# Layer 1 of a two-layer interaction network: leftover rows as one stacked rounded matmul, two of four K-tiles as three rounded matmuls each, and warming matmuls tied to landed gathers

### Which function is being tuned?

```python
e = stack([tbl_f[ids[:, f]] for f in range(32)], axis=1)   # B=512, F=32, D=32
x0 = prev = e
for W in (filter_0, filter_1):          # (1024, 128), then (4096, 128)
    z = einsum('bhd,bmd->bhmd', x0, prev).reshape(b, h * m, d)
    prev = relu(einsum('bpd,pn->bnd', z, W))
    outs.append(prev)
z = sum(concatenate(outs, axis=1), axis=-1)                # (512, 256)
h = concatenate([z, dense_ctx], axis=1)
h = maximum(h @ W_top1 + b_top1, 0)
h = maximum(h @ W_top2 + b_top2, 0)
y = h @ W_top3
```

### Which lines change?

The 16 leftover rows are computed three times in one 96-row group; ScalarE writes their rounded value to all 96 rows of `few`, VectorE replaces rows 32 to 63 by the rest, and the weights `w_few` have the rounded part in the first 64 rows and the rest in the last 32, so that one rounded matmul gives all three partial products. K-tiles 2 and 3 are split by ScalarE (rounded part) and VectorE (rest), and each is contracted in three rounded matmuls; K-tiles 0 and 1 stay plain. The weights are split once at the start. The order of the products, of the shift DMAs and of the steps changes, and each K-tile has a semaphore of its own. The warming matmuls of the start now wait until the first 24 gathers have landed instead of until 27 have been passed by GpSimd's queue.

```diff
--- before.py
+++ after.py
@@ -55,11 +55,12 @@
 PER_STEP = HG * ED
 UNITS = G * PER_STEP
 J = 5
+FEW = 3 * F
 EARLY = 11
 LATE_TILES = 5
 GATHER_TILES = 8
 WARM = 8
-NEARLY = 5
+NEARLY = 8
 K1T = 3
 
 
@@ -67,8 +68,13 @@
 STAGE = 5
 X_T = 10
 X_REP = 11
-PRODUCT = [16, 18, 20, 22, 24]
-LAYER1 = [18, 20, 22, 24, 26]
+PRODUCT = [20, 22, 16, 18, 14]
+FEW_HI = 15
+FEW_LO = 18
+WHOLE = 2
+Z1_HI = {2: 17, 3: 19}
+Z1_LO = {2: 20, 3: 22}
+LAYER1 = [22, 24, 25, 26, 26]
 CUR1_HI = 27
 CUR1_LO = 28
 SUM1 = 30
@@ -139,6 +145,12 @@
         x_rep = sb("x_rep", [P, COLS])
         rolled = sb("rolled", [P, J, COLS])
         z1 = sb("z1", [P, J, COLS])
+        z1_hi = sb("z1_hi", [P, J - 1 - WHOLE, COLS], F32R)
+        z1_lo = sb("z1_lo", [P, J - 1 - WHOLE, COLS], F32R)
+        w1_hi = sb("w1_hi", [P, J - 1 - WHOLE, N1], F32R)
+        w1_lo = sb("w1_lo", [P, J - 1 - WHOLE, N1], F32R)
+        few = sb("few", [FEW, COLS], F32R)
+        w_few = sb("w_few", [FEW, N1], F32R)
         cur1_hi = sb("cur1_hi", [P, 2, COLS], F32R)
         cur1_lo = sb("cur1_lo", [P, 2, COLS], F32R)
         sum1 = sb("sum1", [P, BLOCKS, COLS])
@@ -284,18 +305,17 @@
 
                 again = not isinstance(tile, int)
                 sp.wait_ge(s_x_rep, tile + 1)
-                for j in range(J - 1):
+                if again:
+                    sp.wait_ge(s_z_few, tile)
+                sp.dma_start(rolled[0:FEW, J - 1], x_rep[F // 2:F // 2 + FEW]).then_inc(
+                    s_rolled[J - 1], 16)
+                for j in (2, 3, 0, 1):
                     if again:
-                        sp.wait_ge(s_z1, J * (tile - 1) + j + 1)
+                        sp.wait_ge(s_z1[j], tile)
                     for q in range(Q):
                         k = Q * j + q
                         sp.dma_start(rolled[F * q:F * (q + 1), j], x_rep[k:k + F]).then_inc(
                             s_rolled[j], 16)
-
-                if again:
-                    sp.wait_ge(s_z1, J * tile)
-                sp.dma_start(rolled[0:3 * F, J - 1], x_rep[F // 2:F // 2 + 3 * F]).then_inc(
-                    s_rolled[J - 1], 16)
 
             shift(1)
             with sp.Fori(2, NT) as tile:
@@ -309,13 +329,13 @@
 
         @block.gpsimd
         def _(pool):
-            def gather(dest, of_ids, fields):
+            def gather(dest, of_ids, fields, landed=s_gather):
 
                 for f in fields:
                     nc.gpsimd.indirect_dma_start(
                         out=dest[:, f, :], out_offset=None, in_=tables[f],
                         in_offset=bass.IndirectOffsetOnAxis(ap=of_ids[:, f:f + 1], axis=0),
-                    ).then_inc(s_gather, 16)
+                    ).then_inc(landed, 16)
 
             def spots(fields, n):
 
@@ -330,7 +350,7 @@
                 pool.wait_ge(s_rows, t)
 
             def move_rows(t):
-                pool.wait_ge(s_gather, 16 * F * (t + 1))
+                pool.wait_ge(s_gather, 16 * (NEARLY + F * t))
                 nc.gpsimd.tensor_copy(rows[:, bass.ds(t, 1)].rearrange("p o f d -> p (o f) d"),
                                       next_rows[:]).then_inc(s_rows, 1)
 
@@ -370,10 +390,10 @@
 
             pool.wait_ge(s_ids, 16)
 
-            gather(rows[:, 0], ids[:, 0], range(F - NEARLY))
-            pool.sem_inc(s_nearly, 1)
+            gather(rows[:, 0], ids[:, 0], range(F - NEARLY), s_nearly)
             gather(rows[:, 0], ids[:, 0], range(F - NEARLY, F))
-            pool.wait_ge(s_gather, 16 * F)
+            pool.wait_ge(s_nearly, 16 * (F - NEARLY))
+            pool.wait_ge(s_gather, 16 * NEARLY)
             pool.sem_inc(s_rows, 1)
             gather(rows[:, 1], ids[:, 1], range(EARLY))
             tile_work(-1, 0)
@@ -381,7 +401,7 @@
             late = spots(range(EARLY, F), LATE_TILES * G)
             for k in range(PER_BLOCK - 2):
                 tile_work(k // 2, k % 2, late[k * G:(k + 1) * G], 1)
-            pool.wait_ge(s_gather, 16 * F * 2)
+            pool.wait_ge(s_gather, 16 * (NEARLY + F))
             pool.sem_inc(s_rows, 1)
 
 
@@ -405,6 +425,9 @@
             for g in range(0, G, 2):
                 nc.scalar.activation(w2_hi[:, g:g + 2], w2[:, g:g + 2], ACT.Copy).then_inc(
                     s_w2_hi, 1)
+            act.wait_ge(s_w1, 1)
+            nc.scalar.activation(w_few[:], w1[0:FEW, J - 1], ACT.Copy).then_inc(s_w_few_hi, 1)
+            nc.scalar.activation(w1_hi[:], w1[:, WHOLE:J - 1], ACT.Copy).then_inc(s_w1_hi, 1)
             act.wait_ge(s_dense_in, DENSE_IN)
             nc.scalar.activation(dense_f[:], dense[:], ACT.Copy).then_inc(s_dense_hi, 1)
             nc.scalar.activation(w_dense_f[:], w_dense[:], ACT.Copy).then_inc(s_dense_hi, 1)
@@ -429,9 +452,26 @@
 
                 act.wait_ge(s_x_t, tile + 1)
                 if due(tile - 1):
-                    act.wait_ge(s_z1, J * tile)
+                    act.wait_ge(s_z_few, tile)
+                    for j in range(J - 1):
+                        act.wait_ge(s_z1[j], tile)
                 dest, x_t = (x_rep, x_bank) if due(tile) else (x_first, first_x_bank)
                 nc.scalar.activation(dest[:], x_t[:], ACT.Copy).then_inc(s_x_rep, 1)
+
+            def few_hi(tile):
+
+                act.wait_ge(s_z_few, tile + 1)
+                if due(tile):
+                    act.wait_ge(s_l1, J * tile)
+                nc.scalar.activation(few[:], z1[0:FEW, J - 1], ACT.Copy).then_inc(s_few_hi, 1)
+
+            def round_z1(tile, j):
+
+                act.wait_ge(s_z1[j], tile + 1)
+                if due(tile):
+                    act.wait_ge(s_l1, J * (tile - 1) + j + 1)
+                nc.scalar.activation(z1_hi[:, j - WHOLE], z1[:, j], ACT.Copy).then_inc(
+                    s_z1_hi[j], 1)
 
             def relu_hi(tile, par):
                 act.wait_ge(s_l1, J * (tile + 1))
@@ -470,6 +510,11 @@
                             copy_scale(tile, its_pair, par)
                         for tile, _, par in layer1_work(pair, p, s, X_REP):
                             copy_x(tile, par)
+                        for tile, _, _ in layer1_work(pair, p, s, FEW_HI):
+                            few_hi(tile)
+                        for j in Z1_HI:
+                            for tile, _, _ in layer1_work(pair, p, s, Z1_HI[j]):
+                                round_z1(tile, j)
                         for tile, _, par in layer1_work(pair, p, s, CUR1_HI):
                             relu_hi(tile, par)
                         if live(2 * pair + p) and s % WAYS == 1:
@@ -514,20 +558,50 @@
             nc.vector.tensor_tensor(w_dense_f[2 * F:], w_dense[2 * F:],
                                     w_dense_f[2 * F:].bitcast(F32), ALU.subtract).then_inc(
                                         s_dense_f, 1)
-            dve.wait_ge(s_zeroed, 4)
+            dve.wait_ge(s_w1_hi, 1)
+            nc.vector.tensor_tensor(w1_lo[:], w1[:, WHOLE:J - 1], w1_hi[:].bitcast(F32),
+                                    ALU.subtract).then_inc(s_w1_lo, 1)
+            dve.wait_ge(s_w_few_hi, 1)
+            nc.vector.tensor_tensor(w_few[2 * F:], w1[2 * F:FEW, J - 1],
+                                    w_few[2 * F:].bitcast(F32), ALU.subtract).then_inc(
+                                        s_w_few, 1)
+            dve.wait_ge(s_zeroed, 3)
 
             def product1(tile, j):
 
-                rows = slice(0, P if j < J - 1 else 3 * F)
+                few_rows = j == J - 1
+                rows = slice(0, FEW if few_rows else P)
                 if due(tile):
                     shifted, x = rolled[rows, j], x_bank[rows]
-                    dve.wait_ge(s_rolled[j], 16 * (Q if j < J - 1 else 1) * tile)
-                    dve.wait_ge(s_l1, J * (tile - 1) + j + 1)
+                    dve.wait_ge(s_rolled[j], 16 * (1 if few_rows else Q) * tile)
+                    if few_rows:
+                        dve.wait_ge(s_few, tile)
+                    elif j < WHOLE:
+                        dve.wait_ge(s_l1, J * (tile - 1) + j + 1)
+                    else:
+                        dve.wait_ge(s_z1_lo[j], tile)
                 else:
                     shifted, x = banks_rolled[j][rows], x_first[rows]
                     dve.wait_ge(s_x_rep, 1)
                     dve.wait_ge(s_first[j], 1)
-                nc.vector.tensor_tensor(z1[rows, j], shifted, x, ALU.mult).then_inc(s_z1, 1)
+                nc.vector.tensor_tensor(z1[rows, j], shifted, x, ALU.mult).then_inc(
+                    s_z_few if few_rows else s_z1[j], 1)
+
+            def take_rest1(tile, j):
+
+                dve.wait_ge(s_z1_hi[j], tile + 1)
+                if due(tile):
+                    dve.wait_ge(s_l1, J * (tile - 1) + j + 1)
+                nc.vector.tensor_tensor(z1_lo[:, j - WHOLE], z1[:, j],
+                                        z1_hi[:, j - WHOLE].bitcast(F32),
+                                        ALU.subtract).then_inc(s_z1_lo[j], 1)
+
+            def few_lo(tile):
+
+                dve.wait_ge(s_few_hi, tile + 1)
```

(48 more changed lines are left out.)

### What does the profiler show before the change?

The page is one execution under the profiler, slowest core; times in us unless marked ns, Lnnn a source line. Parts: engine busy times, 40 slices in busy tenths (PEclk is TensorE's granted clock), DMA queues, the critical chain, the costliest instruction groups (busy, mean ns, idle before and its releaser), DMA issues.

```text
span 951.8 us, 18128 instructions
## 1 busy us (share of the span) xinstructions
PE 908.1 (95%) x3610; PEld 667.8 (70%) x3610; DVE 727.3 (76%) x2358; ACT 640.2 (67%) x2191; POOL 725.2 (76%) x421
## 2 busy tenths in 40 slices
PE   0499999999999999999999999999999999999998
PEld 0167777777777777777777777777777777777774
DVE  4067887778888877888888778888877788888883
ACT  2047777776776777777777777776776777767663
POOL 6668888877888888888988888887866766666661
PEclk9799999999999999999999999999999999999999
DMA  5022211112222111122221111222111111111000
GB/s 192 12 62 55 57 47 41 41 40 53 55 54 55 44 39 40 44 55 54 55 54 41 39 41 47 55 54 55 52 33 39 36 50 52 52 52 47 7 1 0
DMA packets 33574, 45.29 MB, mean 48 GB/s; under 512 B 11057, under 2 KB 13873, under 8 KB 33426
## 3 DMA queue, kind: packets, MB, share of 16 engines
q1 hardware_dynamic: 29458, 42.97, 16.5%
q0 software_dynamic: 4096, 2.11, 1.6%
HBM read 6.43 MB, written 0.00 MB: 7 GB/s over the span
## 4 chain that ended last, share of the span: by engine, by line
PE 92%; POOL 3%; DVE 2%; issue 1%; DMA 0%; ACT 0%; DVEq 0%; POOLq 0%
PE bank L737 25%; PE bank L739 25%; PE bank L738 25%; PE acc L724 14%; POOL rows L315 3%; PE x_bank L686 1%; DVE acc_v L576 1%; PE bank L801 1%; DVE sums L641 0%; PE bank L701 0%; PE bank L780 0%; PE bank L796 0%; DMA rows<-in_tbl,ids_sb 0%; PE bank L807 0%; DMA ids_sb<-in_ids 0%
## 5 line engine op out<-in xcount | busy, mean ns | idle before, releaser
L343 POOL TENSOR_TENSOR acc_p<-acc_p,terms 128x1024 f32<-128x1024 f32 x223 | 535.1, 2399 | 167.8 <-ACT terms L460 165.2
L576 DVE SCALAR_TENSOR_TENSOR acc_v<-bank,scale,acc_v 128x128 f32<-128x128 f32 x1984 | 535.6, 342 | 164.0 <-PE bank L739 163.3
L460 ACT ACTIVATE terms<-bank,scale 128x128 f32<-128x128 f32 x1792 | 488.0, 383 | 226.6 <-PE bank L739 226.5
L737 PE MATMUL bank<-w_hi,cur_hi 128*128 128x512 f32 x1024 | 470.7, 460 | 3.6 <-DVE acc_v L576 2.2
L739 PE MATMUL bank<-w_hi,cur_lo 128*128 128x512 f32 x1024 | 406.3, 397 | 0.0
L738 PE MATMUL bank<-w_lo,cur_hi 128*128 128x512 f32 x1024 | 405.2, 396 | 0.0
L737 PEld LDWEIGHTS bank<-w_hi,cur_hi 128*128 128x128 f32 x1024 | 193.2, 189 | 87.6 <-issue 29.9
L738 PEld LDWEIGHTS bank<-w_lo,cur_hi 128*128 128x128 f32 x1024 | 194.0, 189 | 76.9 <-issue 37.1
L739 PEld LDWEIGHTS bank<-w_hi,cur_lo 128*128 128x128 f32 x1024 | 193.3, 189 | 46.8
L724 PE MATMUL acc<-z,w 128*128 128x512 f32 x320 | 163.0, 592 | 0.6 <-DVE z L530 0.6
L530 DVE TENSOR_TENSOR z<-rolled,x_bank 128x512 f32<-128x512 f32 (+1 forms) x155 | 104.8, 676 | 1.9 <-issue 0.6
(11 more groups left out here) (69 smaller groups left out, 234.3 us busy)
## 6 DMA issues: line engine op xcount, KB each, us to landing
rolled<-x_rep SPq DMA_DIRECT2D x496, 64.0 KB, 2.0
rolled<-x_rep SPq DMA_DIRECT2D x31, 192.0 KB
w<-in_w SPq DMA_DIRECT2D x1, 2048.0 KB, 8.7
rows<-in_tbl,ids_sb POOLq DMA_INDIRECT x64, 2.4
w_top_sb<-in_w_top SPq DMA_DIRECT2D x2, 512.0 KB, 9.2
next_rows<-in_tbl,next_ids POOLq DMA_INDIRECT x64, 2.4
w<-in_w_forth SPq DMA_DIRECT2D x1, 320.0 KB, 3.5
w_back<-in_w_back SPq DMA_DIRECT2D x1, 320.0 KB, 4.1
```

The source lines that it names most:

```text
L343: nc.gpsimd.tensor_tensor(acc4_p[:, par], acc4_p[:, par], terms[:, place], ALU.add).then_inc(s_added_p, 1)
L460: last = nc.scalar.activation(dest[:, c, hh], bank[:, N2 * hh:N2 * (hh + 1)], ACT.Copy, scale=scale[:, par, h, d:d + 1])
L576: nc.vector.scalar_tensor_tensor(out=total, in0=src, scalar=x_h, in1=total, op0=ALU.mult, op1=ALU.add).then_inc(s_added_v, 1)
L737: nc.tensor.matmul(bank[:], hi, w2_hi[:, g], start=True, stop=False)
```

### How fast was the old version?

| | before |
|---|---|
| median time | 954.53 us |
| the profiled execution's own time | 953.59 us |
| its span | 951.8 us |
| TensorE busy | 908.1 us (95%) |
| VectorE busy | 727.3 us (76%) |
| ScalarE busy | 640.2 us (67%) |
| GpSimd busy | 725.2 us (76%) |
| chain of waits, TensorE's share | 92% (layer 2's three matmuls 25% each, layer 1's 14%) |
| mean granted TensorE clock | 0.991 |
| first transpose of tile 0 starts | 46.92 us |
| the five products of tile 0 | 3.08 us from 49.85 us on |

### What did the forecast say?

The prediction took TensorE's matmuls to set the pace: 954.5 us, less 31 us of TensorE work, plus 19 us of stalls and 1 us at the start, gives 943.5 us, range 929 to 956.

### Faster or slower?

Run time went up by 5.9%.

The changed kernel took 1010.77 us (median of 4 runs, 1008.66 to 1013.16), the kernel before 954.65 us beside it: ratio 1.0591, 95% interval 1.0558 to 1.0624. The profiled execution took 1008.66 us.

The account below looks back on a forecast made before the run.

Parts of the forecast that it names:

- I put at 0.65 us like its other 512-column operations: Price of each of VectorE's three new subtractions a tile, taken from its other operations on 512 columns: 0.65 us.
- the sum: The forecast's total: 954.5 - 31 (TensorE work) + 19 (stalls, 0.6 us a tile) + 1 (start) = 943.5 us.
- TensorE's work did fall: Layer-1 matmuls: five plain ones (4.30 us) become two plain and seven rounded (3.33 us), 0.97 us less a tile.
- VectorE's lag was the danger: Steps 14 to 22: VectorE's extras delay the banks TensorE needs; stalls of 0.6 us a tile, 19 us in all.
- the stalls ate most of the gain: Steady tiles: stalls of 0.6 us hand back most of the 0.97 us that TensorE saves a tile.
- one stall behind step 18: Behind step 18 VectorE's lag passes the allowed slack again, by 0.5 us; the plain matmul at 22 brings relief.
- The stall forecast behind step 14: Behind step 14 VectorE's lag was to pass the allowed slack by 0.1 us.
- 2.08 + 1.35 - 2.80: At step 14: VectorE's eight scaled additions (2.08 us) plus sum and small product (1.35), against TensorE's two steps (2.8).
- the 0.85 us allowed: Lag VectorE may have before TensorE waits, as the seventh of eight additions frees the needed bank: some 0.85 us.
- the longer chain through copy and subtraction in the first tile: Start: three subtractions in the first tile's serial products cost about 1.5 us; earlier-ending warming gives back about 0.5 us.
- the strongest way to a slower kernel: VectorE's backlog exceeds the banks' slack by 1.2 us a tile, through slower subtractions or late ScalarE copies: 962 us; slower 0.12.

### Why was the prediction wrong?

The prediction was 943.5 us, range 929 to 956, with 0.83 on faster. Measured were 1010.77 us.

**The main cause.** VectorE's three new subtractions a tile read both inputs from SBUF, and such an instruction waits until GpSimd's running add is over. They take 1.60 us (K-tiles 2 and 3) and 1.22 us (leftover rows) in the mean instead of 0.68 us, which makes VectorE 75 us busier than it would be. It therefore frees the banks of its even steps late, and the time in which TensorE stands waiting for one goes from 2.2 to 61.3 us. With only their first input taken from a PSUM bank (which holds other numbers, so the results are not those of the reference), count, size and places of all instructions staying, they took 0.68 to 0.70 us and the kernel 950.66 us, 60 us less: more than the whole loss of 56 us. With GpSimd's large adds cut to 8 columns and the subtractions left as they are, they took 0.68 us in the median and the kernel 952.64 us.

**The rule behind it.** The Trainium skill, page "SBUF — State Buffer", section "Who interferes with whom", says that a VectorE instruction with two SBUF inputs contends with a GpSimd instruction that reads SBUF, since the second input comes through an interface that the two share; its section "Summary: rules for kernel authors" adds that the second one to issue blocks fully until the first finishes. This case's trace agrees on the wait: a subtraction that met an add with 1.65 us to go took 2.20 us, one that met 0.22 us took 0.77 us, each ending 0.55 us behind the add. Who was issued first, the trace doesn't show (see the last point of this document).

**The step that failed** is "I put at 0.65 us like its other 512-column operations". The size of the instructions was the same, the place of their inputs was not: all the 512-column rows that I took the price from have one input in PSUM (`x_bank`, `acc`). I read the rows by shape, not by operands. Measured were 1.60 and 1.22 us in its place, and stalls of 2.7 us a tile where the sum had 0.6 us. The trace of the kernel before held the warning: one VectorE sum with both inputs in SBUF took 1246 ns there against a median of 415 ns, beside a GpSimd add.

**What held.** TensorE's work did fall: in the changed trace a K-tile's three rounded matmuls start 0.23 us apart. VectorE's lag was the danger, and it is passed on as described, by banks of even steps that come free late: in the tile read from the trace TensorE stood for 1.9 us before 502.66, behind step 18, and for 1.3 us before 510.80, behind step 22. With subtractions of 0.69 us the stalls ate most of the gain, as forecast: a tile took 26.98 us instead of 27.11 us.

**What was mis-sized even so.** For that case the sum said 0.37 us a tile less (0.97 less 0.6), and 0.13 us was measured with the inputs in PSUM; so VectorE's backlog takes back some 0.8 us of 0.97 us. About 0.5 us of it is one stall behind step 18, as forecast. The stall forecast behind step 14 did not come, and the prediction's own terms don't give it: 2.08 + 1.35 - 2.80 is a lag of 0.63 us, within the 0.85 us allowed. Some 0.1 us comes from one single tile, the last: there two more VectorE adds, which sum up the finished blocks (0.96 and 1.53 us), fall into the crowded steps, TensorE stood for 2.72 us and the tile took 30.6 us. The warming matmuls now end at 45.3 us, 1.7 us before the transposes, whose clock is then at the full level (granted 1.00 from 45 to 50 us; before it was 0.53). That about pays for the longer chain through copy and subtraction in the first tile, whose first `cur_hi` comes at 56.4 us against 55.9 us before: 0.5 us more where the sum had 1 us.

**The other side.** The sentence on the strongest way to a slower kernel named slower subtractions, and put the time at 962 us: right in kind, a backlog beyond the banks' slack by 1.2 us a tile. The changed kernel's tiles take 28.86 us where 26.1 us would be TensorE's work alone (27.11 less 0.97), so the stalls are 2.7 us a tile.

**What the leftover rows cost alone.** With the stacked matmul alone, so with a single subtraction of 32 rows a tile, the kernel took 983.17 us, 3% more than before, though 0.63 us of TensorE's work a tile had gone. Two things add up. But for the first and the last, tiles in which the subtraction waited for nothing took 27.1 to 27.5 us, as before, so the new places of the work and the subtraction's own 0.68 us had used up the 0.63 us. Where it waited, the tile grew with the wait, up to 29.3 us for a subtraction of 2.40 us, behind which TensorE stood for some 2.15 us. In five such tiles the granted clock fell behind the stall as well (0.66 in a stretch of 5 us, matmuls every 0.43 instead of 0.23 us), and they took 30.8 to 30.9 us. The length of the stall does not decide that: of two stalls of 2.14 and 2.15 us in that run one was followed by the lower clock and the other not, and in the full change one of 2.18 us (before 533.10) was not (granted 1.00 from 533 to 538 us). What decides was not tried.

**Why the place decides.** With the products of the kernel before reading both inputs from SBUF, VectorE got 31 us busier and the time stayed at 955.15 us. Those products lie where GpSimd is mostly at a gather or near the end of an add, and where a plain matmul of layer 1 gives VectorE 3.66 us for two steps. The change put its subtractions into steps in which TensorE needs 2.8 us for two, and took that plain matmul away from steps 18 and 20. This is argued from two kernels that differ in more than the place; no run moved the subtractions alone.

### What carries over to other kernels?

Price a VectorE instruction by a row with the same operands in the same memories, not by one of the same shape: with both inputs in SBUF it can wait for a whole GpSimd add (the add takes 2.4 us here, the subtraction 0.68 us without it). A row whose longest instruction is three times its median, as the `sum_p` of the kernel before, says that something of this kind is at work. Before moving work from the bounding engine to one that is busy 76% of the time, lay the new instructions beside the two-step budget of the place where they land, and beside what GpSimd does there. Let one operand stay in PSUM where it can: it took the whole loss away here, though in a run that computed other numbers, so a correct kernel with it is still to be made.

### What did the runs show of the hardware that I had not expected?

- The wait is for what is left of the GpSimd add, not a sharing: the subtraction's duration was the overlap plus 0.55 us (2.20 = 1.65 + 0.55; 0.77 = 0.22 + 0.55). All 76 subtractions above 0.71 us end 0.54 to 0.56 us behind a GpSimd add or fold, and so do the 81 long products of the kernel before when both their inputs are in SBUF. It goes both ways: GpSimd's second fold took 893 ns in the mean with the change, 741 ns before, and with those products GpSimd was 756.9 us busy instead of 725.2 us.
- GpSimd's gathers did not lengthen such an instruction: in the changed kernel one at 557.60 us lay wholly beside a gather and took 0.68 us.
- A stall of 2.14 us of TensorE was followed by matmuls at half rate for 4 us, and such a tile took 1.6 us more than one with a stall of 2.15 us and the granted clock at 1.00 (30.9 against 29.3 us).
- Not explained: a small subtraction starts at 528.69 us, 0.56 us before the record of the fold that it seems to wait for (529.25 to 530.55 us), and ends 0.56 us behind that fold. Spans on GpSimd are rough, so who was first can't be read here.
